# Expert stages and their read-back merged into one block; retention scores from a Gram matrix instead of projected keys

## The chip, the cores and the metric

The kernel runs on one core of a Trainium2 chip. The metric is the device time of one execution in microseconds (us). Engines: PE (TensorE, matmuls and transposes), DVE (VectorE), ACT (ScalarE), POOL (GpSimd), SP (SyncE, which issues most DMAs). Each runs its own instruction stream; they meet at semaphores, and at barriers.

## What is computed

A two-layer block on 2048 tokens of width 256 (16 batches of 128), in float32. Cut to what matters here:

```python
# layer 0, cross attention by retention; x is normalised, k = v = ctx_2048
Q = einsum('bshd,hde->bshe', xh, Wh)      # 2 heads of 128
K = einsum('bshd,hde->bshe', kh, Wh)      # the same Wh
V = einsum('bshd,hde->bshe', vh, Wh)
scores = einsum('bshe,bthe->bhst', Q, K) / sqrt(hd)
A = maximum(abs((scores * decay).sum(axis=0)), 1.0)
O = einsum('hst,bthe->bshe', A, V)        # then a group norm, a relu gate, a projection
x = x + ...
x = x + top1_of_4_experts(layernorm(x))   # hidden width 1024
x = x + cross_attention(layernorm(x))     # 16 heads, keys and values of ctx_2048
x = x + top4_of_16_experts(layernorm(x))  # hidden width 256
```

## The kernel before

The program is a list of phases. Each phase but the two lists of experts opens one block: in it every engine has its own program, and at its end all five engines drain and meet at a barrier before any of them starts on the next block. The tokens lie in 16 tiles of 128 rows (T = 16), often taken in 4 chunks of 4 tiles (NCH, CH).

**Context phase** (L176). SP loads the identity, Wh, the four context chunks, x and then constants and weights. For each chunk PE transposes the 4 tiles (L230), projects the transposed chunk to keys (L239, two matmuls of 128x512) and to values (L246, eight of 128x128). ACT keeps one half of each result, DVE the other: the transposed chunk into one of two buffers (DVE L285), the keys (L289), the values (L291). Between chunks DVE takes the statistics of x (L302, 5, 8 and 3 tiles after chunks 1, 2 and 3) and closes them (L140 to L156).

**Retention scores** (L323). POOL waits for the constants and finds 1/std (L168), DVE normalises x (L431), PE transposes it (L363), makes queries with Wh (L371), the gate (L378), and the scores (L385) from queries and keys, summed over the batches.

**Experts.** Routing sorts the tokens into blocks of 128 rows of one expert: 19 blocks in layer 0 (NB0), 80 in layer 1 (NB1). In an expert block POOL gathers each block's rows with an indirect DMA (L1048) and scatters the results to an array in HBM with another (L1054): y0 in layer 0, y1 in layer 1. At the end POOL waits until all scatters have landed (L1057):

```python
    for i in range(bufs):
        pool.wait_ge(stored[i], 16 * ((nb - i + bufs - 1) // bufs))
```

Then comes the end of the block (L1088 in layer 0, L1788 in layer 1). In layer 0 `m.recycle()` follows (L127 to L132): POOL clears the semaphores used so far, and a second barrier of all engines follows. The names of cleared semaphores stay in the listings further down, where the same numbers serve again.

**Combine and project** (L1282, layer 0). SP loads y0 in two parts (L1312, L1313). DVE adds each tile to x (L1320), keeps the key and value projections (L1325) and takes statistics (L1336, twice a tile). PE transposes the context tiles (L1384), whose copies in ACT (L1432) it then projects to keys and values (L1399) into two PSUM banks in turn; tile t waits until DVE has emptied the bank of tile t-2. The second half does the same for the queries. POOL adds a bias at the end (L1441). The attention phase (L1445) follows.

**Last combine** (L1226, layer 1). SP loads the 16 tiles of y1 (L1244, four expert rows a token), ACT scales them (L1256), DVE sums them (L1266, L1275, L1279), SP stores pairs of tiles as they are done (L1247).

Of the kernel before, what the change touches and what calls it, by code (L numbers as in the profile page):

```python
# [1 line left out]

# [42 lines left out]
def rounds(eng, start, end):  # L45


    yield start
    if end - start > 1:
        with eng.Fori(start + 1, end) as i:  # L50
            yield i

# [123 lines left out]
def context_phase(m, a):  # L176
# [5 lines left out]
    m.head_w_in, m.a_w_in, m.late_in = head_w_in, w_in, late_in  # L182
    turned, ct_ready = m.sem("ctx_turned"), [m.sem(f"ct_ready{i}") for i in range(2)]
    kt_made, v_made = m.sem("kt_made"), m.sem("v_made")
    kt_kept, v_kept = m.sem("kt_kept"), m.sem("v_kept")
# [3 lines left out]
    ct = m.stage[:, 2048:4096].rearrange("p (u c n) -> p u c n", u=2, c=DC)  # L189
# [5 lines left out]
    ktp, vp = m.ps[2:4], m.ps[4:6]  # L195
# [3 lines left out]
    with nc.Block() as block:  # L199

        @block.sync
        def _(sp):
# [6 lines left out]
            sp.dma_start(m.const[:, P:], a["const"][:, P:]).then_inc(head_w_in, 16)  # L209
# [13 lines left out]
        def _(pe):  # L223
# [10 lines left out]
            def products(q):  # L234
                pe.wait_ge(ct_ready[q % 2], 2 * (q // 2 + 1))
                if q >= 1:
                    pe.wait_ge(kt_kept, 2 * q)
                for h in range(RH):
                    mm = pe.matmul(ktp[h][:, :], head_w[:, h], ct[:, q % 2, h], start=True, stop=True)  # L239
                mm.then_inc(kt_made, 1)  # L240
                if q >= 1:
                    pe.wait_ge(v_kept, 2 * q)
                for k in range(CH):
                    for h in range(RH):
                        at = (k % 2) * D + h * P
                        mm = pe.matmul(vp[k // 2][:, at:at + P], ct[:, q % 2, h, k * P:(k + 1) * P], head_w[:, h],  # L246
                                       start=True, stop=True)
                mm.then_inc(v_made, 1)

            pe.wait_ge(head_w_in, 32)  # L250
            transposes(0)
# [6 lines left out]
        def _(act):  # L258
            def keep_turned(q):
                act.wait_ge(turned, q + 1)  # L260
                if q >= 2:
                    act.wait_ge(v_made, q - 1)
                act.copy(ct[:, q % 2, 0], turn[q % 2][0][:, :]).then_inc(ct_ready[q % 2], 1)

            def keep_products(q):
                act.wait_ge(kt_made, q + 1)
                act.copy(kt[:, 0, q * 512:(q + 1) * 512], ktp[0][:, :]).then_inc(kt_kept, 1)
                act.wait_ge(v_made, q + 1)
                act.copy(v[:, q * CH:q * CH + 2], vp[0][:, :].rearrange("p (k n) -> p k n", k=2)).then_inc(v_kept, 1)

            keep_turned(0)
# [6 lines left out]
        def _(dve):  # L278
            steps = m.dve_steps(dve)

            def keep_turned(q):
                dve.wait_ge(turned, q + 1)
                if q >= 2:
                    dve.wait_ge(v_made, q - 1)
                dve.tensor_copy(ct[:, q % 2, 1], turn[q % 2][1][:, :]).then_inc(ct_ready[q % 2], 1)  # L285
# [37 lines left out]
def retention_scores_phase(m, a):  # L323
# [11 lines left out]
    kt = m.rows[:, 0:4096].rearrange("p (h n) -> p h n", h=RH)  # L335
# [4 lines left out]
    head_w = m.proj[:, 0:RH * P].rearrange("p (h e) -> p h e", h=RH)  # L340
# [5 lines left out]
    with nc.Block() as block:  # L346
# [9 lines left out]
        def _(pe):  # L356
# [9 lines left out]
            def products(q):  # L366
# [3 lines left out]
                for h in range(RH):  # L370
                    mm = pe.matmul(qp[h][:, :], head_w[:, h], xt[:, q % 2, h], start=True, stop=True)  # L371
# [10 lines left out]
                for h in range(RH):  # L382
                    for k in range(CH):
                        b = q * CH + k
                        mm = pe.matmul(sp_[h][:, 0:P], qt[:, h, k * P:(k + 1) * P], kt[:, h, b * P:(b + 1) * P],  # L385
# [3 lines left out]
            pe.wait_ge(m.a_w_in, 64)  # L389
            transposes(0)  # L390
# [78 lines left out]
        def _(pool):  # L469
            pool.wait_ge(m.head_w_in, 48)  # L470
# [589 lines left out]
def experts0_phase(m, a):  # L1060
# [11 lines left out]
    y_ready = sem("e0_y_ready")  # L1072
    m.ctx_again = m.stage[:, 1024:5120].rearrange("p (t n) -> p t n", t=T)
# [14 lines left out]
    with nc.Block() as block:  # L1088

        @block.gpsimd  # L1090
        def _(pool):
            gather_and_scatter(m, pool, a, 0, xg, rows_in, [turned], yo, [y_ready], stored, NB, BUFS, 2)

        @block.sync
        def _(sp):

            for i, w in enumerate(("Wq", "Wk_img", "Wv_img", "Wo")):
                sp.dma_start(m.proj[:, i * 512:(i + 1) * 512].rearrange("p (c n) -> p c n", c=DC),
                             a[f"L1_xattn_{w}"].rearrange("(c p) n -> p c n", c=DC)).then_inc(m.c_w_in, 16)
            for i, w in enumerate(("bq", "bk_img", "bv_img", "gq", "gk_img", "bo")):  # L1100
                sp.dma_start(m.bias[:, i * D:(i + 1) * D], a[f"L1_xattn_{w}"].partition_broadcast(P)).then_inc(m.c_w_in, 16)
            sp.dma_start(m.ctx_again, a["ctx_2048"].rearrange("(t p) d -> p t d", p=P)).then_inc(m.c_w_in, 16)

        @block.tensor
        def _(pe):
            def turn_rows(b):
                pe.wait_ge(rows_in[0], 16 * (b + 1))
                pe.wait_ge(xt_ready, b)
                for c in range(DC):
                    mm = pe.transpose(x_turn[:, c * P:(c + 1) * P], xg[:, 0, c * P:(c + 1) * P], ident)  # L1110
                mm.then_inc(turned, 1)

            def gate_up(b, e, u):
                if u == 0:
                    pe.wait_ge(xt_ready, b + 1)
                pe.wait_ge(h_ready[u], b)
                for w, ps in ((wg, g_ps[u]), (wu, u_ps[u])):
# [916 lines left out]
```

## Time and profile before

| | |
|---|---|
| median of 3 runs | 936.61 us (935.19 to 943.73) |
| the profiled execution's own time | 936.3 us |
| its span, first to last instruction | 934.5 us |
| PE busy | 783.0 us |
| DVE busy | 535.0 us |
| ACT, POOL busy | 319.5 us, 301.7 us |

Start times in all rows are microseconds from the start of the span. A row of the timeline gives start, duration, engine, line of the kernel, operation, output<-inputs, shapes, a count where equal instructions are merged, and in brackets the idle time of the engine before it and what ended it. A "q" behind an engine's name (POOLq, SPq) marks instructions of its sequencer: DMA issues, semaphore waits, drains, branches.

### The profile page before, as it was taken

To read this page: it belongs to the slowest core of one execution; us is meant where nothing else is said; L and a number is where in the kernel's file an instruction comes from. 1 tells how busy PE (TensorE), PEld (TensorE's weight loads), DVE (VectorE), ACT (ScalarE), POOL (GpSimd) and SP (SyncE) were. 2 spreads that over 40 slices of the span, in tenths; PEclk is the share of its full clock that TensorE was granted. 3 is DMA by queue.
4 is the path that set the end of the run, shared out by engine and by line. 5 is a ranking of instruction groups with operands and counts; after the bars stand their busy time and mean duration, and the time that the engine had idled before them with its cause. 6 is when DMAs were issued, how large, how long until landed. Compare 5 with 4: busy or idle time off the path is not lost. (4 is left out here: it accounts for less than half of the span.)

```text
span 934.5 us, 13899 instructions
## 1 busy us (share of the span) xinstructions
PE 783.0 (84%) x3856; PEld 502.5 (54%) x3857; DVE 535.0 (57%) x1198; ACT 319.5 (34%) x632; POOL 301.7 (32%) x306
## 2 busy tenths in 40 slices
PE   7797756999999997887899997456999999999910
PEld 5575543666666665445456554254566666666610
DVE  3536861222222221587788885794766777766628
ACT  2124331222222222112567674253322222222217
POOL 0156301111111111036433331002566666666420
PEclk9798877999999999899899998777999999999965
DMA  8620166000000000202700000771222222222239
GB/s 259 256 105 1 58 213 186 23 22 22 22 22 22 22 22 18 90 1 91 270 1 0 0 0 1 233 307 34 74 84 90 84 85 89 84 90 86 66 132 351
DMA packets 46077, 84.53 MB, mean 90 GB/s; under 512 B 5664, under 2 KB 31136, under 8 KB 45792
## 3 DMA queue, kind: packets, MB, share of 16 engines
q1 hardware_dynamic: 36544, 58.21, 17.7%
q0 software_dynamic: 9504, 25.96, 9.0%
q8 instruction: 14, 0.23, 0.1%
q14 instruction: 15, 0.12, 0.0%
HBM read 64.89 MB, written 19.27 MB: 90 GB/s over the span
## 5 line engine op out<-in xcount | busy, mean ns | idle before, releaser
L1855 PE MATMUL psum<-weights,stage 128*128 x320 | 146.6, 601 | 2.0 <-ACT stage L1908 1.7
L1048 POOL DMA_INDIRECT stage<-xn,source x99 | 97.9, 988 | 137.9 <-issue 56.3
L1120 PE MATMUL psum<-weights,stage 128*128 x304 | 139.1, 601 | 0.6 <-ACT stage L1183 0.6
L1219 DVE TENSOR_TENSOR rows<-psum,rows 128x512 f32<-128x512 f32 x38 | 26.3, 692 | 171.4 <-ACT rows L1174 171.4
L1054 POOL DMA_INDIRECT y<-bias,dest x80 | 79.7, 997 | 64.7 <-DVE bias L1821 52.6
L1800 DVE TENSOR_TENSOR stage<-psum,rows 128x512 f32<-128x512 f32 x80 | 51.5, 686 | 75.2 <-PE psum L1855 75.2
L1855 PEld LDWEIGHTS psum<-weights,stage 128*128 128x128 f32 x320 | 58.6, 193 | 61.7 <-issue 61.7
L1120 PEld LDWEIGHTS psum<-weights,stage 128*128 128x128 f32 x304 | 55.8, 193 | 57.4 <-issue 57.4
L1876 PE MATMUL psum<-weights,proj 128*128 x320 | 75.9, 380 | 2.1 <-ACT proj L1916 2.1
L1054 POOL DMA_INDIRECT y<-stage,dest x19 | 18.8, 991 | 173.9 <-ACT stage L1188 173.9
L1139 PE MATMUL psum<-weights,rows 128*128 x304 | 72.1, 380 | 1.5 <-ACT rows L1178 1.5
L1139 PEld LDWEIGHTS psum<-weights,rows 128*128 128x128 f32 x304 | 56.3, 190 | 17.0 <-issue 11.1
L1876 PEld LDWEIGHTS psum<-weights,proj 128*128 128x128 f32 x320 | 57.7, 190 | 9.2 <-issue 3.1
L1923 ACT COPY stage<-psum 128x512 f32<-128x512 f32 x37 | 21.7, 586 | 118.4 <-PE psum L1845 118.4
L1174 ACT ACTIVATE rows<-psum 128x512 f32<-128x512 f32 x38 | 22.7, 597 | 110.4 <-PE psum L1120 110.4
L168 POOL TENSOR_TENSOR rstd<-tmp,const 128x4 f32<-128x4 f32 (+3 forms) x12 | 22.4, 1874 | 109.0 <-DVE tmp L156 41.7
L1738 POOL TENSOR_TENSOR weights<-stage,const 128x512 f32<-128x512 f32 x32 | 32.8, 1044 | 52.0 <-ACT stage L1670 50.3
L1504 DVE TENSOR_REDUCE stage<-psum 128x8 f32<-128x1024 f32 x32 | 39.0, 1220 | 15.4 <-PE psum L1580 15.4
L1028 PE MATMUL psum<-stage 128*128 128x128 f32 x160 | 26.2, 326 | 21.0 <-DVE stage L961 20.9
L1681 ACT COPY weights<-psum 128x512 f32<-128x512 f32 x64 | 36.0, 590 | 19.4 <-PE psum L1590 19.4
L1912 ACT ACTIVATE stage<-stage 128x512 f32<-128x512 f32 x40 | 25.2, 631 | 45.3 <-DVE stage L1803 45.3
L1590 PE MATMUL psum<-const,weights 128*128 128x128 f32 x256 | 38.5, 283 | 2.5 <-ACT weights L1675 2.5
(225 smaller groups left out, 1375.6 us busy)
## 6 DMA issues: line engine op xcount, KB each, us to landing
weights<-in_L_ffn_gate_up_proj SPq DMA_DIRECT2D x16, 512.0 KB, 10.0
rows<-y SPq DMA_DIRECT2D x12, 512.0 KB, 8.7
weights<-in_L_ffn_Wg SPq DMA_DIRECT2D x4, 1024.0 KB, 11.1
weights<-in_L_ffn_Wu SPq DMA_DIRECT2D x4, 1024.0 KB, 13.1
xn<-stage SPq DMA_DIRECT2D x8, 512.0 KB, 3.2
weights<-in_L_ffn_Wd SPq DMA_DIRECT2D x4, 1024.0 KB, 9.7
weights<-in_L_ffn_down_proj SPq DMA_DIRECT2D x16, 256.0 KB, 5.5
rows<-_L_ffn_gate_up_proj_bias SPq DMA_DIRECT2D x1, 4096.0 KB, 15.9
```

Source lines behind the costliest of these rows:

```text
L1048: pool.indirect_dma_start(rows_in[:, i], None, a[f"xn{n}"], bass.IndirectOffsetOnAxis(ap=m.source[:, b:b + 1], axis=0)).then_inc(rows_in_s ...
L1054: pool.indirect_dma_start(a[f"y{n}"], bass.IndirectOffsetOnAxis(ap=m.dest[:, d:d + 1], axis=0), out[:, i], None).then_inc(stored[i], 16)
L1120: mm = pe.matmul(ps[:, :], xt[:, c], rhs, start=(c == 0), stop=(c == DC - 1))
L1139: mm = pe.matmul(y_ps[:, 0:D], ht[:, u, c], rhs, start=(u == 0 and c == 0), stop=(u == 1 and c == FC - 1))
L1219: steps.did(dve.tensor_tensor(prod[:, u], g_ps[u][:, :], sig[:, u], ALU.mult))
L1504: return steps.did(dve.tensor_reduce(top[:, c * HH:(c + 1) * HH], scores[:, c], X_AXIS, ALU.max))
L1590: mm = pe.transpose(pt_ps[g % 2][:, i * P:(i + 1) * P], prob[:, u, at * P:(at + 1) * P], ident)
L1681: act.copy(pt[:, g], pt_ps[g % 2]).then_inc(pt_kept, 1)
L1738: pool.tensor_tensor(kw[:, c], kt[:, u, c].unsqueeze(1).to_broadcast([P, HG, S]), heads, ALU.mult).then_inc(k_wide, 1)
L1800: ins = dve.tensor_tensor(gu_sb[:, u, w], gu[u][:, w], gub[:, bass.ds(e[w] * 2 * F1, 2 * F1)], ALU.add)
L1855: mm = pe.matmul(gu[u][:, w], xt[:, u, w, c], rhs, start=(c == 0), stop=(c == DC - 1))
L1876: mm = pe.matmul(out, ht[:, u, w, c], rhs, start=(c == 0), stop=(c == DC - 1))
```

## The change

There are two parts.

First, the experts' block and the block that reads its rows back become one block, in both layers: each engine runs its expert program and goes on with its part of the read-back, with no drain and no barrier between. What the barrier ordered, a wait on SP now orders: before its loads of y0 SP waits for the semaphore of the scatters at its full count, and before the loads of y1 for the four semaphores of the scatters. POOL still waits for them as before. `recycle()` moves from before the combine to behind it, ahead of the attention phase.

Second, the keys are no longer projected. Since queries and keys use the same Wh, the scores are x Wh Wh^T ctx^T. The context phase makes Wh Wh^T once (two transposes, two copies in ACT, two matmuls), the scores phase multiplies the normalised x by it in place of Wh, and the scores take the transposed context itself, which is kept whole (in the room that the keys had) and no longer in two buffers. The two key matmuls and the two key copies of each chunk are gone. The constants get a semaphore of their own, since PE now waits for Wh and the identity alone.

```diff
@@ context phase
-    kt = m.rows[:, 0:4096].rearrange("p (h n) -> p h n", h=RH)
+    ct = m.rows[:, 0:4096].rearrange("p (h n) -> p h n", h=RH)
+    wht = m.stage[:, 5120:5376].rearrange("p (h d) -> p h d", h=RH)
+    gram = m.stage[:, 5376:5632].rearrange("p (h d) -> p h d", h=RH)
...
-            sp.dma_start(m.const[:, P:], a["const"][:, P:]).then_inc(head_w_in, 16)
+            sp.dma_start(m.const[:, P:], a["const"][:, P:]).then_inc(m.const_in, 16)
...
             def products(q):
                 pe.wait_ge(ct_ready[q % 2], 2 * (q // 2 + 1))
                 if q >= 1:
-                    pe.wait_ge(kt_kept, 2 * q)
-                for h in range(RH):
-                    mm = pe.matmul(ktp[h][:, :], head_w[:, h], ct[:, q % 2, h], start=True, stop=True)
-                mm.then_inc(kt_made, 1)
-                if q >= 1:
                     pe.wait_ge(v_kept, 2 * q)
...
             pe.wait_ge(head_w_in, 32)
+            for h in range(RH):
+                mm = pe.transpose(gp[0][:, h * P:(h + 1) * P], head_w[:, h], ident)
+            mm.then_inc(m.wh_turned, 1)
+            pe.wait_ge(m.wht_kept, 1)
+            for h in range(RH):
+                mm = pe.matmul(gp[1][:, h * P:(h + 1) * P], wht[:, h], wht[:, h], start=True, stop=True)
+            mm.then_inc(m.gram_made, 1)
             transposes(0)
...
             def keep_products(q):
-                dve.wait_ge(kt_made, q + 1)
-                dve.tensor_copy(kt[:, 1, q * 512:(q + 1) * 512], ktp[1][:, :]).then_inc(kt_kept, 1)
                 dve.wait_ge(v_made, q + 1)
...
@@ retention scores
-                    mm = pe.matmul(qp[h][:, :], head_w[:, h], xt[:, q % 2, h], start=True, stop=True)
+                    mm = pe.matmul(qp[h][:, :], gram[:, h], xt[:, q % 2, h], start=True, stop=True)
...
+            pe.wait_ge(m.gram_kept, 1)
             transposes(0)
@@ combine and project
+        sp.wait_ge(m.y0_stored, 16 * NB0)
         sp.dma_start(y[:, 0:U], y_rows[:, 0:U]).then_inc(y_first, 16)
@@ last combine
+        for i, stored in enumerate(m.y1_stored):
+            sp.wait_ge(stored, 16 * (NB1 // len(m.y1_stored)))
         for t in range(T):
             sp.dma_start(spots[t], y_rows[:, t]).then_inc(y_in[t], 16)
@@ the phases
+def one_after_the_other(m, before, after):
+    with m.nc.Block() as block:
+        @block.vector
+        def _(dve):
+            before.vector(dve)
+            after.vector(dve)
...
 def first_experts(m, a):
     logits_phase(m, a, 0)
     routing_phase(m, a, 0)
-    experts0_phase(m, a)
+    one_after_the_other(m, experts0_programs(m, a), combine_and_project_programs(m, a))
     m.recycle()
...
-    experts1_phase(m, a)
-    last_combine_phase(m, a)
+    one_after_the_other(m, experts1_programs(m, a), last_combine_programs(m, a))
...
-          first_experts, combine_and_project_phase, attention_phase, second_experts]
+          first_experts, attention_phase, second_experts]
```

How the instructions stand, at three places. PE in the context phase, before, over chunks 0 to 2 (L230 transposes, L239 keys, L246 values):

```order
L230 MATMUL psum<-const,weights 128x128 [waits ct_ready0,ctx_in2]
L230 MATMUL psum<-const,weights 128x128 x7
L239 MATMUL psum<-stage,proj 128x512 [waits kt_kept,ct_ready1]
L239 MATMUL psum<-stage,proj 128x512
L246 MATMUL psum<-proj,stage 128x128 [waits v_kept]
L246 MATMUL psum<-proj,stage 128x128 x7
L230 MATMUL psum<-const,weights 128x128 [waits ct_ready1,ctx_in3]
```

The same place after the change, with the start of the phase (L266 and L270 are the new matrix, L249 the transposes, L260 the values):

```order
L266 MATMUL psum<-const,proj 128x128 [waits head_w_in]
L266 MATMUL psum<-const,proj 128x128
L270 MATMUL psum<-stage 128x128 [waits wht_kept]
L270 MATMUL psum<-stage 128x128
L249 MATMUL psum<-const,weights 128x128 [waits ctx_in0]
...
L249 MATMUL psum<-const,weights 128x128 [waits ct_ready0,ctx_in2]
L249 MATMUL psum<-const,weights 128x128 x7
L260 MATMUL psum<-proj,rows 128x128 [waits v_kept,ct_ready1]
L260 MATMUL psum<-proj,rows 128x128 x7
L249 MATMUL psum<-const,weights 128x128 [waits ct_ready1,ctx_in3]
```

The key matmuls between transposes and values are gone, and four small matmuls stand ahead of the first chunk.

SP from the last load of the first expert block to the loads of y0, before (the two branches are the end of one block and the start of the next):

```order
L1102 DMA stage<-in_ctx_2048 128x16x256
L1088 UNCONDITIONAL_BRANCH
L1310 UNCONDITIONAL_BRANCH [waits barrier_Pool_Activation_PE_DVE_SP_release]
L1312 DMA weights<-y0 128x4x256
L1313 DMA weights<-y0 128x12x256
L1308 UNCONDITIONAL_BRANCH
```

And after:

```order
L1117 DMA stage<-in_ctx_2048 128x16x256
L1323 DMA weights<-y0 128x4x256 [waits e0_stored0]
L1324 DMA weights<-y0 128x12x256
L1953 UNCONDITIONAL_BRANCH
L1492 UNCONDITIONAL_BRANCH [waits barrier_Pool_Activation_PE_DVE_SP_release]
```

The wait on all engines in front of the load has become a wait on the scatters' semaphore; nothing else stands behind it on SP.

POOL from its last scatter in the first expert block, before:

```order
L1088 UNCONDITIONAL_BRANCH [waits e0_stored0]
L130 ISA [waits barrier_Pool_Activation_PE_DVE_SP_gather]
L1434 UNCONDITIONAL_BRANCH [waits barrier_Pool_Activation_PE_DVE_SP_gather]
```

And after (L185 is 1/std, L1448 the bias, L147 the clearing of semaphores):

```order
L185 TENSOR_TENSOR rstd<-tmp,const 128x4 [waits var_ready,e0_stored0]
L185 TENSOR_TENSOR rstd<-tmp,const 128x12
L1448 TENSOR_TENSOR x<-x,bias 128x256 [waits c_xn_ready,c_w_in]
...
L1953 UNCONDITIONAL_BRANCH [waits bo_added]
L147 ISA [waits barrier_Pool_Activation_PE_DVE_SP_gather]
L1733 UNCONDITIONAL_BRANCH [waits barrier_Pool_Activation_PE_DVE_SP_gather]
```

POOL's end of block and the clearing now stand behind its share of the combine.

## Rows read from the trace of the kernel before

**Rows 1.** The page: the chain that ended last, shares of the span by line (in part).
```profile
DMA rows<-y 1%; DVE rows L1275 1%; DVE x L1279 1%; DVE x L1266 1%; ACT rows L1256 0%; DVE stage L1275 0%; SPq L1244 0%; DVEq L1239 0%
```

**Rows 2.** Timeline at the end of layer 1's experts.
```profile
896.50 0.97 POOL L1054 DMA_INDIRECT y<-bias,dest  x1 [0.30 <-issue]
903.88 5.93 SPq L1244 DMA_DIRECT2D rows<-y  x12
```

**Rows 3.** The instructions of L1788, the end of that block: durations ns min/median/max, first and last start.
```profile
L1788 POOLq COMPARE_BRANCH  x1: 37/37/37, 899.0 to 899.0; - x1
L1788 POOLq DRAIN  x1: 4467/4467/4467, 899.2 to 899.2; - x1
```

**Rows 4.** The instructions of L1088, the end of layer 0's expert block, columns as in rows 3.
```profile
L1088 POOLq COMPARE_BRANCH  x1: 38/38/38, 373.3 to 373.3; - x1
L1088 POOLq DRAIN  x1: 3157/3157/3157, 373.5 to 373.5; - x1
L1088 SPq EVENT_SEMAPHORE  x1: 17/17/17, 376.8 to 376.8; - x1
```

**Rows 5.** Timeline from there into the combine.
```profile
368.21 1.99 PE L1139 MATMUL psum<-weights,rows 128*128 x8 [0.76 <-ACT rows L1178]
...
377.78 0.38 SPq L1312 DMA_DIRECT2D weights<-y  x1
377.83 1.08 PE L1384 MATMUL psum<-const,stage 128*128 128x128 f32 x4 [7.64 <-PEq L132]
...
381.73 0.48 DVE L1320 SCALAR_TENSOR_TENSOR x<-weights,pick_w,x 128x256 f32<-128x256 f32 x1 [17.56 <-DMA weights<-y]
...
382.12 1.88 PE L1399 MATMUL psum<-proj,weights 128*128 128x512 f32 x4
...
384.06 1.88 PE L1399 MATMUL psum<-proj,weights 128*128 128x512 f32 x4
...
411.07 0.69 DVE L1325 TENSOR_TENSOR rows<-psum,bias 128x512 f32 x1
```

**Rows 6.** Windows there: PE, PEld, DVE, ACT, POOL busy (count), granted clock, DMA share, GB/s.
```profile
377.80:381.20 3.40, 3.33 (x7) 1.88 (x8) 0.00 (x0) 0.75 (x2) 0.00 (x0) 0.50 0.60 189
381.20:384.60 3.40, 3.40 (x12) 1.59 (x11) 2.69 (x6) 0.71 (x2) 0.00 (x0) 0.99 1.05 357
```

**Rows 7.** Timeline at the end of the combine, POOL and SP.
```profile
431.25 0.73 POOL L1441 TENSOR_TENSOR x<-x,bias 128x256 f32 x1 [0.33 <-DVE weights L1328]
437.14 5.78 POOL L168 TENSOR_TENSOR rstd<-tmp,const 128x8 f32<-128x8 f32 x2 [5.16 <-POOLq L1308]
```

**Rows 8.** Timeline of the context phase, PE and DVE.
```profile
6.72 3.65 PE L230 MATMUL psum<-const,weights 128*128 128x128 f32 x16 [6.72 <-DMA weights<-in_ctx]
14.89 1.04 PE L230 MATMUL psum<-const,weights 128*128 128x128 f32 x8
15.77 1.88 PE L239 MATMUL psum<-stage,proj 128*128 128x512 f32 x4
17.49 1.95 PE L246 MATMUL psum<-proj,stage 128*128 128x128 f32 x16
...
20.08 1.72 DVE L302 BATCH_NORM_STATS2 stats<-x 128x6 f32<-128x256 f32 x5
23.85 0.69 DVE L291 COPY rows<-psum 128x512 f32<-128x512 f32 x1 [0.86 <-PE psum L246]
30.61 0.38 SPq L352 DMA_DIRECT2D weights<-in_L_ffn_Wg  x1
```

**Rows 9.** L208, the second half of x: issue, and time to landing.
```profile
L208 SPq DMA_DIRECT2D x<-in_x x1: 2914/2914/2914, 5.0 to 5.0; - x1
DMA to landing us min/median/max: 12.0/12.0/12.0
```

**Rows 10.** Windows of the retention scores, columns as in rows 6.
```profile
33.30:39.90 6.60, 5.62 (x19) 4.24 (x20) 3.68 (x10) 1.17 (x2) 0.76 (x1) 0.50 1.03 421
39.90:70.00 30.10, 28.78 (x158) 23.58 (x157) 8.97 (x15) 7.86 (x14) 14.14 (x6) 1.00 0.44 174
```

More of the change, by code:

```diff
@@ L51, in rounds, with nothing @@
             yield i
+@dataclass
+class Programs:
+    sync: Callable
+    vector: Callable
+    tensor: Callable
+    scalar: Callable
+    gpsimd: Callable
+def nothing(eng):
+    pass
 class Steps:
@@ new lines, in vector @@
+    def vector(dve):
+        steps = m.dve_steps(dve)
+        base = steps.n
+        for b in rounds(dve, 0, NB):
+            steps.n = base + b * 2
+            for u in range(2):
+                dve.wait_ge(sig_ready[u], b + 1)
+                steps.did(dve.tensor_tensor(prod[:, u], g_ps[u][:, :], sig[:, u], ALU.mult))
+                steps.wait()
+                dve.wait_ge(h_turned[u], b)
+                dve.tensor_tensor(hid[:, u], u_ps[u][:, :], prod[:, u], ALU.mult).then_inc(h_ready[u], 1)
+        steps.n = base + NB * 2
@@ L1341, in _, with scalar @@
+    def scalar(act):
+        for src_turned, bank, out, ready, made in ((ctx_turned, ctx_turn, ct, ct_ready, kv_made),
+                                                   (x_turned, x_turn, xt, xt_ready, q_made)):
+            for j in rounds(act, 0, T // U):
                 for u in range(U):
                     t = j * U + u
-                    combine(t)
-                    keep_kv(t, u)
-                    dve.wait_ge(combined, t + 1)
-                    count(m.stats[:, 0], t, tile(m.x, t))
@@ L1347, in _ @@
-                    dve.wait_ge(kv_kept, t + 1)
-                    count(m.stats[:, 1], t, tile(qkv, t)[:, D:2 * D])
-                if isinstance(j, int):
-                    dve.wait_ge(y_rest, 16)
-            steps.n = steps.n + 2 * T
-            steps.wait()
-            finish_stats(m, dve, steps, m.stats[:, 0], m.mean[:], m.tmp[:, 3, 0:T], LN_EPS, T).then_inc(m.var_ready, 1)
-            wait_rstd(m, dve, NORM, first=True)
-            for t in range(U):
-                normalise(t)
@@ L1434, in _ @@
-        @block.gpsimd
-        def _(pool):
-            find_rstd(m, pool, NORM)
-            pool.wait_ge(m.c_w_in, 176)
-            for t in rounds(pool, 0, T):
-                pool.wait_ge(xn_ready, t + 1)
-                pool.tensor_tensor(tile(m.x, t), tile(m.x, t), bo, ALU.add).then_inc(biased, 1)
-            pool.wait_ge(biased, T)
+                    act.wait_ge(src_turned, t + 1)
+                    if late(t, 2):
+                        act.wait_ge(made, t - 1)
+                    act.copy(out[:, u % 2], bank[u % 2][:, 0:D].rearrange("p (c n) -> p c n", c=DC)).then_inc(ready, 1)
@@ L1445, in attention_phase, with gpsimd @@
+    def gpsimd(pool):
+        find_rstd(m, pool, NORM)
+        pool.wait_ge(m.c_w_in, 176)
+        for t in rounds(pool, 0, T):
+            pool.wait_ge(xn_ready, t + 1)
+            pool.tensor_tensor(tile(m.x, t), tile(m.x, t), bo, ALU.add).then_inc(biased, 1)
+        pool.wait_ge(biased, T)
+    return Programs(sync=sync, vector=vector, tensor=tensor, scalar=scalar, gpsimd=gpsimd)
 def attention_phase(m, a):
@@ L1942, with _ @@
-SCRATCH = [("xn0", TOKENS), ("y0", TOKENS * K0 + P * NB0), ("xn1", TOKENS), ("y1", TOKENS * K1 + P * NB1)]
+            before.gpsimd(pool)
+            after.gpsimd(pool)
+        @block.sync
+        def _(sp):
+            before.sync(sp)
+            after.sync(sp)
 def first_experts(m, a):
```

781 lines of the change are left out of this document (386 added, 395 removed).

## The prediction

> **What bounds the kernel now.** I read the page first: in the table above PE is busy for 783.0 of the span's 934.5 us, so most of the program is PE's, and the change touches it only at three seams. The profiled execution took 936.3 us, 1.8 more than its span, and stands 0.3 below the median of the runs; I count from 936.3 and take the 1.8 as fixed. Then I read what ends last at each seam.
>
> At the end of layer 1 the chain of waits runs through the loads of y1, ACT and DVE of the last combine [rows 1], so whatever starts those loads sets the end of the kernel. The timeline has POOL's last scatter issued at 896.50 for 0.97, and the first load of y1 only at 903.88, 6.4 after the issue's end [rows 2]. The rows of the block's last line say what lies between. POOL's branch at 899.0 comes after its waits for the scatters: the data had landed then. Next stands a drain of POOL of 4.467 us, from 899.2 to 903.7 [rows 3], and right behind it SP issues. So the data waited nearly 5 us for POOL's drain.
>
> Layer 0 has the same picture: POOL past its waits at 373.3, a drain of 3.157 from 373.5, SP through the barrier at 376.8 [rows 4]. Then come the clearing of semaphores and its second barrier, and the load goes out at 377.78. Here PE stands idle too, 7.64 us, up to 377.83. DVE's first combine follows at 381.73, which it had waited for 17.56 us, and DVE and PE keep one pace from there: products of one tile at 382.12, of the next at 384.06, the copy of the last tile at 411.07 [rows 5].
>
> The context phase starts on PE at 6.72 when data land, and ends when DVE ends: the next phase's first load is issued at 30.61 [rows 8].
>
> **The last combine.** SP's wait passes when the semaphores are full. POOL's own wait for the same ones let it go by 899.0, so the load goes out near 899.03 instead of 903.88: 4.85 less. Nothing else on SP stands behind or before it. What follows (landing, ACT, DVE, stores) is the same work, shifted; POOL's drain then runs at the end of the merged block, beside 20 us and more of combine, and costs nothing. Bounds: 4.0, where SP's four waits cost it some 0.85 more (the nearest price of one step on a queue is the 0.97 of a scatter's issue [rows 2]), and 4.95, where SP gets away with POOL's branch at 898.95.
>
> **Combine and project.** SP's load goes from 377.78 to about 373.38: 4.40 less. PE gains more: the transposes and products of tiles 0 and 1 need no y0 and run from 370.2, where the last expert's matmuls end (368.21 + 1.99 [rows 5]), to about 375. Tile 2 then waits for DVE to empty the first bank. DVE's first combine comes at 381.73 − 4.40 = 377.33; it takes 0.48, and the copy behind it 0.69 [rows 5], so tile 2 starts at about 378.5. 14 tiles at 1.94 (384.06 − 382.12) end at 405.7, and the last copy starts at about 405.85 instead of 411.07: 5.2 less. That holds if PE's clock is high throughout. In before the granted clock was 0.50 (1.2 GHz) from 377.8 to 381.2, after the idle 7.64, and 0.99 in the next stretch [rows 6]. After the change PE works up to about 375 and waits about 3.4. If that is followed by one such low stretch on the 14 tiles, 3.4 us of busy PE do half their work: 1.7 lost, and the gain is 3.5. Between 3.5 and 5.2 I take 4.4, which is also what the load alone gives.
>
> The Trainium skill speaks against me here: in "TensorE: Matmul & The Clock Gate", section "HAM oscillation — how this bites in real kernels", a wait for data between bursts of matmuls makes the burst behind it start at the lower clock, each time anew. The trace agrees for the long wait, by rows 5 and 6. By that rule this term would be the 3.5, and by a clock that outlasts the wait 5.2; the 4.4 needs neither.
>
> **The clearing of semaphores** goes from behind layer 0's experts to behind the combine. What it takes on the path today is SP's way from the first barrier, 376.8 [rows 4], to the load at 377.78 [rows 5]: 0.95 to 0.98. I take 0.95, which I add back at the new place, since all engines stop there as well (bounds 0.9, and 1.2 where the engines come to it further apart). It isn't subtracted a second time, being inside the 4.40. POOL's long drain now comes before this barrier. What hides it: POOL's last addition ends at 431.98 (431.25 + 0.73), and its next work starts only at 437.14, after 5.16 idle [rows 7], while DVE and PE end the combine. A drain of 3.157, or even 4.467, fits in. If that cover were gone the cost is up to 4.5.
>
> **Context phase.** It loses the two key products and two key copies of each chunk. On PE, keys take 1.72 to 1.88 a chunk (15.77 to 17.49 at chunk 1 [rows 8]), 7 us in all; transposes 0.88 (14.89 to 15.77) and values 1.95 stay. Without the keys PE finishes the values of chunk 1 near 16 and DVE copies them by 17, but DVE's statistics need all of x: issued at 5.0, landing 12.0 later, at 17.0 [rows 9]. So DVE begins its statistics at about 17.2 instead of 20.08. From 20.08 to the end it took 10.53 (to 30.61), of which the two remaining key copies go, of the shape that takes 0.69 on DVE, and the wait of 0.86 for PE's values [rows 8]. 10.53 − 1.38 − 0.86 leaves 8.3, so the end comes near 25.5, and at 26.2 where the copies overlap less well than those in the row of 10.53. PE by then has done its last values (by about 21 at the high clock), so DVE bounds the phase. I take 25.9: 4.7 less. Bounds: 5.1, with no wait at all (30.61 − 25.5), and 3.4, if DVE waits for PE once in each of the last two chunks as it did in the row of 0.86.
>
> The new matrix takes two transposes, two copies in ACT and two matmuls in front of chunk 0. All that it needs is Wh and the identity, which are loaded first; the chunk itself arrives at 6.72 [rows 8], and a chain of four short steps, on tiles of 128x256 at most, starts as soon as Wh is there. I cost it at 0; uncovered it would be 1.0, and some work on PE just ahead of the first chunk could raise the clock earlier, which I count as −0.3 at best.
>
> **Retention scores.** The same number of products of the same shapes, with another matrix on one side: 0. It starts 4.7 earlier with all its data there except perhaps weights. Its first 6.60 us ran at clock 0.50 and the next 30.10 at 1.00 [rows 10]; where the switch falls can move by one stretch, ±1.7.
>
> **Sum.** 936.3 − 4.85 − 4.4 − 4.7 + 0.95 + 0 + 0 = 923.3. With every bound at its bad end and the clock's 1.7: 4.0 + 3.5 + 3.4 − 1.2 = 9.7, less 1.7 = 8.0, so 928.3. With every good end: 4.95 + 5.2 + 5.1 − 0.9 = 14.35, and 1.7 more = 16.05, so 920.2.
>
> **Rivals.** *The barrier's wait is only renamed.* If SP's semaphore wait could end no earlier than POOL's drain, the seams would give nothing but the clearing's 0.95 at layer 0, which comes back behind the combine: 936.3 − 4.7 = 931.6. Against it: POOL's branch rows at 899.0 and 373.3 stand ahead of the drains [rows 3, 4], and POOL waited for the same semaphores. For it: no row shows SP released while POOL drains.
>
> *PE bounds the context phase at the low clock.* PE's first 16 transposes took 3.65, twice the 0.88 a chunk of later. With less work between waits the low clock might last through the phase: four chunks of 1.83 + 3.65 from 6.72 end near 28.6 on PE, and with the last copy and the statistics behind it at about 31.5, 0.9 later than now instead of 4.7 earlier: 923.3 + 5.6 = 928.9. Against it: PE would have hardly an idle moment from 6.72 on.
>
> *PE stays at 1.2 GHz in the retention scores.* The key matmuls help to keep PE busy in the context phase; without them it is done by about 21 and idles until the scores begin. If the scores' waits then never let the clock rise, the 28.78 us of busy PE at 1.00 [rows 10] double: 923.3 + 28.8 = 952. It decides from the point where 22.7 us of that work run low (946). Against it: in before the clock rose within 6.6 us there, and within 3.4 after PE's idle 7.64 at the combine [rows 6].
>
> **How the numbers follow.** A measurement of this kernel tells about 1% from no change, 9.4 us: faster is below 927.2, slower above 946.0. The forecast has 0.85, of which 0.04 lies above 927.2; the renamed barrier 0.05, the low clock in the context phase 0.07, both within 1%; the low clock in the scores 0.03, slower. That makes 0.81, 0.16 and 0.03. The range holds the forecast's own 920.2 to 928.3 with half a microsecond for the spread of executions below, and reaches above to the second rival: 919.5 to 930.
>
> **What would show it right or wrong.** After the change SP's first load of y1 should stand within 2.6 us of the end of the last scatter's issue, and the load of y0 near 369 (4.4 + 4.7 earlier than now, by the earlier context); POOL's drains of 3 to 4.5 should still be there, further on, with no one waiting for them. The statistics' last row should end near 26, and the clearing should show as about 1 us in front of the attention phase. If SP's loads still come 6.4 after the scatter's issue, the first rival holds; if the clock row of the scores shows 0.50 far past 40, the third. If all three seams gained and the time is still above 928, something between them became longer.

## The result

The changed kernel takes 927.14 us (median of 4 runs, 925.46 to 927.90); the kernel before, run beside it, 938.73. The ratio is 0.9886 with a 95% interval of 0.9844 to 0.9927. Further runs of the kernel before on other chips gave medians of 935.3 to 935.8, and a second set of the changed kernel 927.97 (ratio 0.9904, 0.9870 to 0.9938): about 1% faster, 7.3 us in the second set and 11.6 in the first, in which two of the four runs of the kernel before took over 940. The forecast was 923.3 with 919.5 to 930.0.

The profiled execution of after took 927.9 against 936.3, so 8.4 less, and the trace splits this. The stretches run from one landmark to the next: a barrier's release of SP, the last scatter's issue, the load behind it.

| stretch | before | after | difference | forecast |
|---|---|---|---|---|
| start to the end of the context phase | 30.53 | 27.53 | −3.00 | −4.7 |
| to the start of layer 0's experts | 108.98 | 108.87 | −0.11 | 0 |
| to their last scatter | 231.37 | 231.49 | +0.12 | 0 |
| to the load of y0 | 6.90 | 2.42 | −4.48 | −4.4 (with the next row) |
| to the end of the combine | 59.24 | 62.34 | +3.10 | |
| clearing of semaphores, at its new place | 0 | 1.03 | +1.03 | +0.95 |
| attention, logits and routing of layer 1 | 202.74 | 202.82 | +0.08 | 0 |
| to the last scatter | 256.74 | 256.79 | +0.05 | 0 |
| to the load of y1 | 7.38 | 2.49 | −4.89 | −4.85 |
| to the end | 30.62 | 30.32 | −0.30 | 0 |

The sum is −8.40. Both loads came as forecast, to 0.1 us. What failed is the combine, which gave back most of what its load had gained, and a third of the context phase's term.

**The last seam.** Timeline of after, POOL and SP (start, duration):

```profile
893.29 0.97 POOL L1072 DMA_INDIRECT y<-bias,dest  x1 [0.30 <-issue]
895.78 1.27 SPq L1257 DMA_DIRECT2D rows<-y  x3
```

The load stands 2.49 after the scatter's start, where it was 7.38 [rows 2]. The instructions of the merged blocks' last line:

```profile
L1953 POOLq COMPARE_BRANCH  x2: 38/38/38, 427.3 to 895.8; - x2
L1953 POOLq DRAIN  x2: 3162/3814/4467, 427.4 to 896.0; - x2
```

These answer to [rows 3, 4]. POOL's branch and SP's load stand at the same 895.8. The drains of 3.162 and 4.467 are still there, to 5 ns as long as before, although the first now begins 59 us after the last scatter of its block instead of 2.6. So POOL's drain is not time that the transfers need.

**The first seam.** Timeline of after, SP, DVE and PE:

```profile
370.31 0.38 SPq L1323 DMA_DIRECT2D weights<-y  x1
...
374.30 0.49 DVE L1330 SCALAR_TENSOR_TENSOR x<-weights,pick_w,x 128x256 f32<-128x256 f32 x1 [13.13 <-DMA weights<-y]
...
375.53 3.75 PE L1408 MATMUL psum<-proj,weights 128*128 128x512 f32 x4 [3.45 <-DVE rows L1335]
...
379.50 2.86 PE L1408 MATMUL psum<-proj,weights 128*128 128x512 f32 x4
```

Windows of after around it, and around PE's next wait, which ends at 409.6 behind the statistics (columns as in [rows 6]; a clock of 1.00 is 2.4 GHz, 0.50 is 1.2):

```profile
372.00:374.80 2.80, 0.08 (x1) 0.00 (x0) 0.50 (x2) 0.37 (x1) 0.00 (x0) 0.97 0.97 331
374.80:381.50 6.70, 5.97 (x9) 2.79 (x10) 5.01 (x12) 0.37 (x1) 0.00 (x0) 0.50 0.50 166
381.50:384.90 3.40, 3.40 (x12) 1.63 (x12) 2.16 (x5) 0.72 (x2) 0.00 (x0) 1.00 0.00 0
405.40:408.80 3.40, 0.00 (x0) 0.00 (x0) 2.40 (x11) 0.00 (x0) 0.74 (x1) 1.00 0.00 0
408.80:415.60 6.80, 5.96 (x17) 4.52 (x18) 3.54 (x9) 1.29 (x4) 6.77 (x8) 0.50 0.00 0
```

The same in before:

```profile
374.50:381.20 6.70, 3.33 (x7) 1.88 (x8) 0.00 (x0) 0.75 (x2) 0.00 (x0) 0.50 0.30 96
...
415.40:418.80 3.40, 3.40 (x11) 2.56 (x11) 2.11 (x5) 1.05 (x3) 3.40 (x4) 0.50 0.00 0
```

The reader is to compare PE's busy time (second number) where the granted clock is 0.50, 1.2 GHz. In before the clock was as long at 0.50, 6.7 us, but half of it fell on an idle PE, and the other half on tiles 0 and 1, which need no y0. PE was then busy up to tile 2, which started 6.28 behind the load, 1.1 later than where PE waits for DVE's copy (5.2 in after): that is all that this low stretch cost. In after PE has done these tiles and is busy for 5.97 of the 6.7 with tiles 2 and 3, on which everything waits; the products of a tile, 1.88 in [rows 5], take 3.75 and 2.86. Behind the statistics it is 5.96 instead of 3.40. From the load to the last copy of the keys and values it takes 1.96 more than in before, from there to the end 1.15 more.

**The context phase.** Timeline of after, DVE, PE and SP:

```profile
17.80 1.73 DVE L319 BATCH_NORM_STATS2 stats<-x 128x6 f32<-128x256 f32 x5 [2.68 <-DMA x<-in_x]
19.45 0.67 DVE L304 COPY rows<-psum 128x512 f32<-128x512 f32 x1
20.04 0.68 DVE L308 COPY rows<-psum 128x512 f32<-128x512 f32 x1
...
20.87 3.75 PE L260 MATMUL psum<-proj,rows 128*128 128x128 f32 x16 [3.58 <-DVE rows L308]
...
24.66 0.69 DVE L308 COPY rows<-psum 128x512 f32<-128x512 f32 x1 [1.31 <-PE psum L260]
...
27.61 0.38 SPq L369 DMA_DIRECT2D weights<-in_L_ffn_Wg  x1
```

x landed at 17.80, 0.8 later than in before. Behind DVE's wait for it stand two copies that need no x. PE waits 3.58 us for the second of them, its last values then run at the lower clock (3.75 instead of 1.95 [rows 8]), and DVE waits 1.31 for these.

### The profile page after: what moved, and what is told of

The parts are those of the page before. It is cut to its first block and busy times, and to the rows that moved or that the text cites. A ratio compares the mean times of both kernels' runs of the same rounds, so it can differ in the third digit from the quotient of the medians.

```text
span 926.1 us, 13848 instructions
## 1 busy us (share of the span) xinstructions
PE 782.1 (84%) x3846; PEld 503.2 (54%) x3847; DVE 531.5 (57%) x1194; ACT 317.7 (34%) x630; POOL 301.2 (33%) x306
## 5 line engine op out<-in xcount | busy, mean ns | idle before, releaser
L1153 PEld LDWEIGHTS psum<-weights,rows 128*128 128x128 f32 x304 | 56.3, 190 | 17.0 <-issue 11.1
L185 POOL TENSOR_TENSOR rstd<-tmp,const 128x4 f32<-128x4 f32 (+3 forms) x12 | 22.4, 1873 | 105.0 <-DVE tmp L173 39.2
## 6 DMA issues: line engine op xcount, KB each, us to landing
weights<-in_L_ffn_Wg SPq DMA_DIRECT2D x4, 1024.0 KB, 11.1
```

The lines of the kernel that those rows point to most:

```text
L1153: mm = pe.matmul(y_ps[:, 0:D], ht[:, u, c], rhs, start=(u == 0 and c == 0), stop=(u == 1 and c == FC - 1))
```

## The experiments

**Each part alone.** Three kernels that undo the rest of the change: `gram_alone` has the old blocks, `merge_last_alone` and `merge_first_alone` have the old keys and one merged layer each. In the split blocks SP's waits fall away, since the barrier orders the loads:

```diff
-    one_after_the_other(m, experts0_programs(m, a), combine_and_project_programs(m, a))
+    one_after_the_other(m, experts0_programs(m, a), NONE)
     m.recycle()
+    one_after_the_other(m, NONE, combine_and_project_programs(m, a))
```

> The context phase and the scores of after, both layers' blocks as before. If the parts add up as the trace of after reads (context 27.61 instead of 30.61, scores as long as before), this is 3.0 us faster than before, about 933.5 by the profiled execution, and each later stage is as long as in before. If the context's gain was given back by what follows (clock in the scores, weights landing later), it is within 1 us of before.

> Keys kept, only layer 1's experts and the last combine in one block. Theory: SP's load comes about 1.5 to 2.6 us after the last scatter's issue instead of 6.4, nothing else changes: 4.9 to 5.2 us faster than before, about 931.3 by the profiled execution. Rival, that the gain needs the other parts: less than 3 us.

> Keys kept, only layer 0's experts and the combine in one block, the clearing of semaphores behind it. Theory (PE's clock): SP's load of y0 comes 4.4 us earlier, but PE's granted clock falls while it waits for y0 and again behind the statistics, and both low stretches lie on working PE, so the stretch from layer 0's experts to the attention phase gets only 0 to 1.5 us shorter, and the time moves by less than 1.5 us. Rival (the loss in after was chance of that execution): the full gain of the load less the clearing, 3.4 us.

| kernel | median (us) | ratio to before | 95% interval |
|---|---|---|---|
| gram_alone | 938.43 | 1.0016 | 0.9991 to 1.0041 |
| merge_last_alone | 929.72 | 0.9928 | 0.9900 to 0.9955 |
| merge_first_alone | 934.30 | 0.9986 | 0.9958 to 1.0013 |

Layer 1's merge is worth 0.7%, 6 us beside the 5.3 of its trace (last scatter to the end); 4.9 to 5.2 were expected. The Gram matrix alone gives nothing, although its context phase ended at 26.08 (3.1 to 4.5 earlier than where the keys are kept): its second case holds, the gain was given back. Layer 0's merge gives 0.1%, within its interval of nothing; its profiled execution fits neither number well, since the stretch from the last scatter to the attention phase was 2.8 us shorter than in before. Landmarks of the executions without idle matmuls show how these terms behave (us from the start, or durations):

| profiled execution | context ends | layer 0's experts start | scatter to load of y0 | load to end of combine | attention |
|---|---|---|---|---|---|
| before | 30.53 | 139.51 | 6.90 | 59.24 | 144.00 |
| merge_last_alone | 29.30 | 137.85 | 6.90 | 59.12 | 143.99 |
| merge_first_alone | 29.16 | 136.67 | 2.42 | 59.96 | 143.98 |
| early_drain (below) | 29.25 | 136.75 | 5.54 | 60.92 | 146.66 |
| gram_alone | 26.08 | 137.70 | 6.91 | 60.72 | 146.74 |
| after | 27.53 | 136.40 | 2.42 | 62.34 | 143.97 |
| after_again (below) | 26.16 | 136.56 | 2.42 | 59.93 | 145.56 |
| stats_late (below) | 24.07 | 136.22 | 2.42 | 60.85 | 143.99 |

Only the seams are fixed to a tenth. Through the stages up to layer 0's experts, whose work on PE is the same, the kernels with keys lose their lag: with keys the context ends at 29.56 and the experts start at 137.70 (means of four), with the Gram matrix and the same order on DVE at 26.59 and 136.89 (means of three). Of 3.0 us, 0.8 are left; fill_one and fill_both, the same code up to there, go from 26.23 to 137.99 and from 24.86 to 136.15. One place where it goes, windows of gram_alone in the stage behind the scores:

```profile
67.10:70.50 3.40, 3.09 (x7) 2.53 (x8) 0.39 (x2) 0.59 (x1) 3.18 (x2) 0.50 0.00 0
70.50:78.76 8.26, 5.57 (x26) 4.57 (x24) 6.61 (x24) 4.10 (x7) 1.52 (x1) 1.00 0.00 0
```

and the same stage in before as one window:

```profile
71.15:81.25 10.10, 7.14 (x32) 6.00 (x32) 7.00 (x24) 4.69 (x8) 4.71 (x2) 0.98 0.00 0
```

The same 32 records of PE (instructions that the profile lists) take 11.62 us instead of 10.10, because 3.09 us of busy PE fell on a low stretch. Over the five stages from the scores to the start of the experts, gram_alone takes 0.44, 1.52 and 0.56 more than before, 0.68 less, and 0.80 more. PE has equal records in each, and is busy for 0.43, 1.52, 0.93, −0.07 and 0.81 longer. So where a stage got longer, PE was busy longer by about as much or more; why the fourth got shorter is not shown.

**after_again**, the changed kernel once more.

> The changed kernel itself, once more. Theory: the stretch from the last scatter of layer 0 to the attention phase is not fixed; it took 65.8 in the first profile, and 63.4 to 64.4 in the kernels with the same code or nearly, so here it may be anything from 63 to 66, as PE's clock falls; the last seam's 2.5 us from scatter to load stays to 0.1. Rival (the code fixes it): 65.8 again. Time within 0.4% of 927.1.

It took 927.97 (925.02 to 928.73), and its last scatter to the attention phase 63.4 instead of 65.8. Its windows at the first seam, to be set beside after's 5.97:

```profile
375.30:378.70 3.40, 2.93 (x4) 1.41 (x5) 3.01 (x8) 0.00 (x0) 0.00 (x0) 0.50 0.90 297
378.70:382.00 3.30, 3.30 (x11) 1.53 (x10) 2.56 (x6) 0.74 (x2) 0.00 (x0) 0.99 0.00 0
```

The same instructions after the same wait of PE (3.43, and 3.45 in after) met the lower clock for 2.93 us of work here and for 5.97 there. The code does not fix it. From tile 2's products to the last copy it was 28.6 here and in merge_first_alone, 30.0 in after, and 27.0 where the clock was high throughout (before, fill_one). So the clock costs the 14 tiles 1.6 to 3.0, half of PE's busy time at the lower clock in each case, where the forecast had one low stretch at 1.7 or none. The Trainium skill says the like of the start of a kernel ("TensorE: Matmul & The Clock Gate", section "What's actually happening": how many matmuls run slow varies from run to run), and these two executions show it in the middle of one.

**stats_late.** DVE's first statistics go behind the copies that had queued behind them:

```diff
-                if q >= 1:
+                if q >= 2:
...
-                    for t in range(*((0, 0), (0, 5), (5, 13), (13, T))[q]):
+                    for t in range(*((0, 0), (0, 0), (0, 8), (8, T))[q]):
```

> After, with DVE's first statistics of x behind its copies of chunk 2 (none after chunk 1, 8 after chunk 2, 8 after chunk 3), so that no copy queues behind the wait for x. Theory: PE gets its last bank by 18 instead of 20.9 and is not idle for 3.6 us; DVE uses the 2.7 us in which it waited for x for two copies, and the phase ends at 25.0 to 25.6 instead of 27.6, 2.0 to 2.6 us less. Rival (only PE's late bank costs): 1.3 less. Rival (x alone sets the end): no gain.

Timeline of stats_late, PE and DVE:

```profile
17.19 2.02 PE L260 MATMUL psum<-proj,rows 128*128 128x128 f32 x16 [0.87 <-DVE rows L308]
...
16.96 2.70 DVE L319 BATCH_NORM_STATS2 stats<-x 128x6 f32<-128x256 f32 x8
19.58 0.67 DVE L308 COPY rows<-psum 128x512 f32<-128x512 f32 x1
20.17 2.70 DVE L319 BATCH_NORM_STATS2 stats<-x 128x6 f32<-128x256 f32 x8
```

The phase ends at 24.07, 0.8 to 3.5 earlier than in the five executions with the old order (24.86 in fill_both to 27.53 in after): PE's last values start at 17.19 instead of 20.87 and take 2.02. What the order of DVE's queue had cost differs by execution: 0.8 in fill_both, where PE's clock stayed high, 2.0 in gram_alone, where x came as early (16.55 and 16.66) but PE's last values met the lower clock, and 3.5 in after, where x came at 17.80 as well. But the time is 926.73 (ratio 0.9899, 0.9859 to 0.9939), which is after's within the intervals, and layer 0's experts start at 136.22, after's 136.40 less 0.2. The 3.5 us went the way of the context's gain: the scores took 0.8 longer than in after, and the stage behind them 11.76 instead of 10.09.

**early_drain.** The kernel before, with a drain of POOL placed ahead of its waits:

```diff
+    pool.drain()
     for i in range(bufs):
         pool.wait_ge(stored[i], 16 * ((nb - i + bufs - 1) // bufs))
```

> Before, with a drain of POOL of its own right behind the last scatter's issue, ahead of the waits for the landing. If the 3.157 and 4.467 us are work that POOL does after its indirect DMAs whenever it is first drained, they now run beside the 2.4 us of flight, the drain at the block's end gets short, and each of the two seams gets 2 to 2.5 us shorter: 4 to 5 us in all. If the drain waits for the transfers to land, or if each drain has that length, nothing is gained, or 3 to 4.5 us lost at each seam.

The added drain's rows (L1056), the drain at the end of layer 0's block (L1089), and the scatters of both layers:

```profile
L1056 POOLq DRAIN  x2: 4378/5505/6632, 367.7 to 896.3; - x2
...
L1089 POOLq DRAIN  x1: 43/43/43, 372.2 to 372.2; - x1
...
L1054 POOL DMA_INDIRECT y<-bias,dest x80: 967/990/1501, 666.3 to 897.5; - x80
L1054 POOL DMA_INDIRECT y<-stage,dest x19: 970/990/1002, 167.6 to 367.9; - x19
```

The drain begins before the scatter's issue is through, and ends at 372.04, 3.2 after the issue's end, and in layer 1 at 902.95, 4.5 after it: the same 3.16 and 4.47, now beside the flight; the drain at the block's end takes only 0.043. The seams get 1.4 and 1.3 us shorter (6.90 to 5.54; 7.38 to 6.09), not the 2 to 2.5 expected, since the drain outlasts the flight. The time did not follow: 936.88, ratio 1.0011 (0.9993 to 1.0029); in its profile the combine took 60.92 and the attention phase 146.66 (59.24 and 144.00 in before). That POOL's drain is work which is done once, at the first drain behind the scatters, is shown; a saving is not.

**fill_one, fill_both.** After, with idle matmuls on PE where it waits in the combine; their result is read by nobody. The cut shows fill_both; fill_one has none between the halves.

```diff
+        def fill(n):
+            for _ in range(n):
+                pe.matmul(q_ps[1][:, D:2 * D], ident, m.proj[:, 0:D], start=True, stop=True)
...
+                if t == 2:
+                    fill(n)
                 products(t, t % 2)
...
-        all_tiles(turn_ctx, keys_and_values)
+        all_tiles(turn_ctx, keys_and_values, 13)
+        fill(15)
```

> After, with 13 matmuls of 128x256 on PE in the combine, before tile 2's products: they write to a half bank that nothing reads, and keep PE busy for 3.4 us while it waits for y0. Theory (PE's clock): the granted clock stays at 1.00 from 372 to 382, tile 2's products take 1.9 instead of 3.75 and tile 3's 1.9 instead of 2.86, and the first half of the combine ends 2.5 to 3.0 us earlier (against the issue of the load of y0). Rival (the wait for y0 or the banks cost it): the work added makes no difference or costs up to 1 us.

> As fill_one, and 15 more of these matmuls between the halves of the combine, where PE waits 4.2 us for the statistics. Theory: clock 1.00 there too, the second half gets another 2.5 to 3.3 us shorter, so the combine ends 5 to 6 us earlier than in after, and the time is about 5.5 us below after's. Rival: PE does not bound the second half, and the second filler gives less than 1 us.

Timeline of fill_one, PE (L1421 are the idle matmuls):

```profile
373.60 5.78 PE L1421 MATMUL psum<-proj,const 128*128 128x256 f32 x26
379.21 1.88 PE L1408 MATMUL psum<-proj,weights 128*128 128x512 f32 x4
...
381.15 1.88 PE L1408 MATMUL psum<-proj,weights 128*128 128x512 f32 x4
```

and its window over tiles 2 to 4:

```profile
376.00:384.00 8.00, 8.00 (x31) 5.12 (x30) 6.33 (x15) 0.75 (x2) 0.00 (x0) 1.00 0.47 156
```

The clock stayed at 1.00 and every tile took 1.88: what slowed the tiles in after was the clock, not the wait for y0 or the banks. But 13 of these matmuls took 5.78 us instead of the 3.4 that I had sized them for, and started tile 2 at 7.22 behind the load instead of 5.2, so the first half ended only 1.0 earlier than in after and 0.5 later than in after_again (the last copy starts 34.23 behind the load, there 35.25 and 33.76). In fill_both the 15 between the halves took 6.6 us where PE waits 4.2, and the second half got 0.2 shorter. fill_one took 928.28 (ratio 0.9925, 0.9904 to 0.9947), fill_both 929.71 (0.9944, 0.9923 to 0.9965): no gain in time over after, where 2.5 to 3.0 and 5.5 us had been expected. In fill_both the clock is 1.00 in the whole combine, and low straight behind it, window at the start of its attention phase, and products of PE there:

```profile
431.67:451.80 20.13, 12.22 (x36) 5.91 (x36) 9.41 (x12) 6.29 (x11) 11.96 (x11) 0.51 0.97 349
...
445.59 1.97 PE L1606 MATMUL psum<-const,weights 128*128 128x128 f32 x8 [1.97 <-ACT weights L1691]
```

where after has

```profile
433.68:453.90 20.22, 12.20 (x76) 6.02 (x76) 11.29 (x14) 7.70 (x14) 13.67 (x12) 0.69 0.97 352
...
447.61 1.09 PE L1599 MATMUL psum<-const,weights 128*128 128x128 f32 x8 [1.97 <-ACT weights L1684]
```

Both come to these products 13.9 us after the start of the phase, behind equal waits; then they take 1.97 against 1.09. In equal time PE gets through 36 records instead of 76, and the phase takes 146.56 instead of 143.97. That the idle matmuls brought this about is not shown: fill_one has 143.97 with them, and gram_alone and early_drain have 146.7 without.

**before_filled, after_filled, late_filled.** The same kind of matmul (the identity with itself) at every longer wait of PE, at the starts and ends of blocks, between the halves of the combine and in the routing, in before, in after and in stats_late:

```diff
+def fill(m, pe, bank, n):
+    for _ in range(n):
+        pe.matmul(m.ps[bank][:, 3 * P:4 * P], m.c("ident"), m.c("ident"), start=True, stop=True)
```

> Before, with idle matmuls on PE (128x128 of the identity with itself, into a bank that nothing reads) wherever PE waits over 2 us around a barrier, between the halves of the combine and in the routing. Nothing else changes. Theory (what the early seams give is given back by PE's clock): busy PE at 1.2 GHz falls from 52 to 64 us in kernels like before to below 30, and the time by half of what goes, some 12 us. Rival: PE's clock at the starts of stages bounds nothing, the time stays or grows by the added work, up to 5 us.

> After, with the same idle matmuls (in the combine they stand before tile 2, where PE now waits). Theory: with the clock held in both, the change shows its whole gain, 10 to 14 us below before_filled (last seam 5.0, first seam 3 to 4 less the clearing 1, context 3 to 4), and the attention phase takes 144.0, not 146.6. Rival (the early seams gain nothing even at a steady clock): 5 to 7 us below before_filled.

> After with stats_late and the same idle matmuls. Theory: another 1 to 2.5 us below after_filled, the lowest of all. Rival: equal to after_filled, since x lands too late.

They took 960.52, 949.56 and 946.47. PE's busy time at the lower clock, added up over all stretches, fell from 54.6 us in before to 8.0 in before_filled, as meant, but the times rose by 20 to 25 over the kernels that they were put into, which neither the theory nor the rival had: one idle matmul took 0.23 us, twice what I had sized, and they outlasted the waits. In the routing of layer 1 alone that cost 14.3 us (58.1 instead of 43.8). So their level says nothing of the clock's price. after_filled is 11.0 below before_filled, inside the expected 10 to 14, but that does not settle it: in before_filled 46 of them kept the first seam's barrier waiting, timeline of PE and SP there:

```profile
373.80 10.44 PE L179 MATMUL psum<-const 128*128 128x128 f32 x92
...
385.40 0.38 SPq L1327 DMA_DIRECT2D weights<-y  x1
```

From the last scatter to the load it was 10.75 instead of 6.90. Without these 3.85 the two stand 7.1 apart, at the rival's bound. The pair is inconclusive. late_filled is 3.1 below after_filled, beyond the 1 to 2.5 expected.

**late_half.** stats_late with half as many of them, to fit the waits: 14 instead of 30 before tile 2, for example.

> late_filled with about half of the idle matmuls at each place (one of them took 0.23 us, 30 took 6.86, so that they had outlasted PE's waits). Theory: the clock stays high as in late_filled, and the excess goes: routing stages about 14.4 and 44 again instead of 17.9 and 58.7, load of y0 to end of combine 58 to 60 instead of 63.4; the sum of the stages gives 915 to 920, below both kernels. Rival (idle matmuls cost as much as the clock gives): 925 to 928, as stats_late.

918.26 (915.59 to 919.26), ratio 0.9810 with 0.9784 to 0.9837: below both kernels, and 8.5 below stats_late. Timeline and windows of late_half (L196 are the idle matmuls):

```profile
366.26 3.29 PE L196 MATMUL psum<-const 128*128 128x128 f32 x28
370.00 1.95 PE L1422 MATMUL psum<-proj,weights 128*128 128x512 f32 x4 [0.45 <-DVE rows L1349]
```

```profile
364.60:397.20 32.60, 32.15 (x118) 17.09 (x117) 26.38 (x62) 5.14 (x14) 0.00 (x0) 1.00 0.20 65
397.20:422.30 25.10, 22.59 (x134) 19.09 (x132) 21.72 (x64) 5.91 (x16) 14.84 (x18) 1.00 0.00 1
```

The idle matmuls end 0.45 before the bank is free, the clock is 1.00 through the combine, and the last copy starts 32.43 behind the load (33.29 in before, 35.25 in after). With the load 4.48 earlier this is 5.3 at the first seam: the upper end of the forecast's term, which it had given for a clock that stays high. Of the 10.3 us between its profiled execution and that of stats_late, 6.8 lie in the stages up to layer 0's experts, which start at 129.43 instead of 136.22, 3.3 in the combine and 2.7 in layer 1's experts, while layer 0's experts took 1.2 longer and the attention phase 1.5. The routing stages are back at 14.0 and 43.3 as expected. The kernel before with half as many was not run, so what the change alone is worth with the clock held stays open.

## Why the prediction was right or wrong

**Right: the seams.** What the loads waited for was POOL's drain behind the landing, and SP's own waits end with the landing: −4.48 and −4.89 where −4.40 and −4.85 were forecast. The branch rows [rows 3, 4] had told it. The first rival (the wait is only renamed) is out.

**Right: the clearing**, 1.03 where 0.95 was forecast; POOL's drain ahead of it hid behind the combine. The new matrix cost nothing: its last matmuls end at 5.71, and chunk 0 started at 6.19 when its data landed, not later than in before (6.72). The 1.0 and the −0.3 that the prediction set beside this 0 rest on no row.

**Wrong: the combine's term.** The step was "between 3.5 and 5.2 I take 4.4". It came out at 1.4 (4.48 less 3.10) in after's profile, at 2.9 in stats_late's (60.85 against 59.24), and at 3.8 in merge_first_alone's and after_again's (59.9 to 60.0). That the mid-point is no likely value here is one fault: the early tiles bring tile 2 forward by 1.1 (5.2 behind the load instead of 6.28), and the clock takes 1.6 to 3.0 back, not 0 or 1.7. It fell behind PE's short wait (3.42 to 3.45 us) in all four executions that have this wait and no idle matmuls, so the 5.2 was never to be had there. The other is a place that I had not looked at: behind the statistics, where the low stretch covered 3.40 us of work in before and 5.96 in after; the second half took 1.15 longer there, and 0.2 in after_again.

**Mis-sized: the context phase.** 4.7 forecast with a lower end of 3.4, 3.0 measured in after, 4.4 in gram_alone and after_again. The execution of before that it was counted from was itself late: the three others with keys end this phase at 29.16 to 29.30 instead of 30.53. "DVE's statistics need all of x" was right, with x landing at 17.80; what the step left out is that the copies of chunks 2 and 3 queue behind this wait on DVE and stop PE, and that PE then runs its last values at 1.2 GHz. stats_late shows what this order costs: 0.8 to 3.5, by the clock and by when x lands.

**Wrong: "0" for the stages between.** I had the retention scores at ±1.7 and everything behind at nothing. In after's own profile that held (−0.11), but over all executions the stages up to layer 0's experts gave most of the context's gain back, and gram_alone is no faster than before. The rows show one part, the stage behind the scores at 11.6 instead of 10.1 us. In gram_alone, four of the five stages are longer, and PE, with equal records, busy longer in each of them.

The range held the time because it reached to the sum of the bad ends: the gain came out at 8.4 against 13.0, and that sum was 8.0. Two terms lie below their own lower ends in after (1.4 under 3.5, 3.0 under 3.4), so this was partly luck; so is on which side of the prediction's 927.2 the time fell, 927.14 in the first set and 927.97 in the second. Added over all stretches, PE was busy at the lower clock for 54.6 us in before and 64.1 in after. At half speed the 9.4 more cost at most 4.7, an estimate from these sums, where the gain fell 4.6 short. In gram_alone it is 76.9, at most 11.1 more than in before, and 7.2 were lost there (4.45 gained in the context phase, the whole 2.75 longer). So the clock is large enough to carry the shortfall; the sums do not say which of this work lay on the path. The rival of a low clock through the context phase missed the mechanism; the one in the scores did not come.

## What to carry to other kernels

A barrier behind indirect DMAs cost POOL's drain here, 3.16 and 4.47 us, on top of the landing. A semaphore wait on the engine that needs the data took it off the path, and its worth could be read to a tenth from the rows of POOL's branch and of the load. A few us saved in front of a PE-bound stage were not worth their face value: look where the stretches at 1.2 GHz fall before, and on which work they will fall after, since a shorter wait can move them from an idle PE onto the critical tiles. Idle matmuls that just fill PE's waits can hold the clock (8.5 us here), but only sized by their measured duration: double the number cost 20 us.

## What the hardware showed that was not expected

- POOL's drain behind indirect DMAs is of one length, 3.16 us in layer 0 and 4.47 in layer 1, 59 us after the last scatter as well as right behind its issue; once done, the next drain took 0.04. What it does in that time no run here shows.
- The same instructions behind the same wait (3.43 and 3.45 us) met 2.93 and 5.97 us of work at the lower clock in two executions of one kernel.
- The attention phase, with no change in it, took 143.97 to 144.00 in six profiles, 145.5 in two (after_again, late_half) and 146.56 to 146.74 in three (fill_both, early_drain, gram_alone). PE's busy time at the lower clock in its first 20 us is 6.0 in the six, 9.4 and 10.1 in the two, and 11.6 to 11.9 in the three. The three kernels with twice as many idle matmuls as late_half, 143.0 to 144.6, are left out here. Why an execution gets one or the other is not shown.
